# Reordered steps of chunks 1 and 2, another bank for the last logits, second residuals on VectorE, two queues for the last pairs, more constant products

### What is the reference?

```
mod = (silu(c) @ w_mod)                      # per batch: sa, ca, ga, sb, cb, gb
h = layernorm(x) * (1 + ca) + sa             # x: 2 x 1024 x 128
u = h @ W_in.T + b_in
s_t = s_{t-1} * decay + B_p * u_t            # along the 1024 tokens
x = x + ga * (layernorm((C_p * s) @ W_out.T + b_out) * gamma + beta)
h = layernorm(x) * (1 + cb) + sb
logits = (h @ gate_w + gate_b) / 0.9         # 8 experts, the best 2 are kept
p = softmax over the 2 kept logits
out = sum over 2 experts of p_e * (gelu(h @ w1_e + b1_e) @ w2_e + b2_e)
x = x + gb * (layernorm(out) * ln_g + ln_b)
```

### What does the change do?

The order of steps is changed on TensorE (`gate_product(1)` ahead of `w_in_product(2)`, `xn_turn(3)` behind `w_out_product(2)`), ScalarE (`make_hT(3)` behind `make_variance(2)`) and VectorE (`make_x1(2)` ahead of `scan(3)`). The logits of the last chunk go to `ps_rank` and wait for the reading of the rank product, and the second layer of the first tile no longer waits for them. The affine rows and the second residuals go from GpSimd (tiles 25 to 34) to VectorE (tiles 17 and 20 to 27). The last pair load is issued by ScalarE, behind the share diagonals. Sixteen constant products, not five, follow the diagonals on TensorE.

```diff
-AFFINE_AT = 25
-RESIDUAL_AT = AFFINE_AT + 2
+RESIDUAL_AT = 20
...
-        ps_logit = [ps_h[1]] * (CHUNKS - 1) + [ps_y[0]]
+        ps_logit = [ps_h[1]] * (CHUNKS - 1) + [ps_rank]
...
 # SyncE
-            for h in range(SLOTS // TWO):
-                load_pairs((GS + SLOTS) // TWO + h)
+            load_pairs((GS + SLOTS) // TWO)
...
 # GpSimd, in the loop over tiles
                 bring_back(t)
-                if t == AFFINE_AT:
-                    pool.wait_ge(s_gates, 2)
-                    affine_row(1, LN_G, ffn_g)
-                if t == AFFINE_AT + 1:
-                    affine_row(1, LN_B, ffn_b)
-                    pool.wait_ge(s_rowb, 3)
-                if RESIDUAL_AT <= t < RESIDUAL_AT + ALL_SLOTS // TWO:
-                    second_residual(t - RESIDUAL_AT)
...
 # ScalarE
             make_h2T(1)
-            make_hT(3)
             make_rows(1)
             make_variance(2)
+            make_hT(3)
             make_x1T(2)
...
             ins.then_inc(s_shares, 1)
+
+            act.wait_ge(s_back[2], 16 * (BACK_BY[2] - BACK_BY[1]))
+            n = slice(ALL_SLOTS - TWO, ALL_SLOTS)
+            nc.scalar.dma_start(pair[:, n], returned_slots[:, n]).then_inc(s_pair[ALL_SLOTS // TWO - 1], 16)
             for h in range((GS + SLOTS) // TWO, ALL_SLOTS // TWO):
                 deviation_y(h)
...
 # VectorE
-                nc.vector.tensor_tensor(rank_e[:], running[:, 1:], by_pair(inside[:]), ALU.add)
+                nc.vector.tensor_tensor(rank_e[:], running[:, 1:], by_pair(inside[:]), ALU.add).then_inc(s_ranked, 1)
...
+            def affine_rows():
+
+                dve.wait_ge(s_gates, 2)
+                for vec, dst in ((LN_G, ffn_g), (LN_B, ffn_b)):
+                    nc.vector.tensor_tensor(dst[:], gates[:, 1], row[:, vec * D:(vec + 1) * D].unsqueeze(1).to_broadcast(
+                        [P, BATCHES, D]), ALU.mult).then_inc(s_rowb, 1)
+
+            def second_residual(h):
+
+                dve.wait_ge(s_rowb, 3)
+                c, n = h * TWO // SLOTS, slice(h * TWO, (h + 1) * TWO)
+                dve.wait_ge(s_x1n, c + 1)
+                nc.vector.tensor_tensor(x_sb[:, n], x_sb[:, n], on_slots(ffn_b, c, TWO), ALU.add).then_inc(s_res2, 1)
...
             order_pages(0)
+            make_x1(2)
             scan(3)
-            make_x1(2)
             inverse(NORM_X1, 2)
...
                 expert_step(t)
+                if t == (GATE_TURN + 1) * U + 1:
+                    affine_rows()
+                if RESIDUAL_AT <= t < RESIDUAL_AT + ALL_SLOTS // TWO:
+                    second_residual(t - RESIDUAL_AT)
                 combine_beside(t)
...
 # TensorE
                 keep_clock(ps_logit[c], warm)
+                if c == CHUNKS - 1:
+                    pe.wait_ge(s_ranked, c)
...
                 if c == CHUNKS - 1:
-                    pe.wait_ge(s_place, CHUNKS - 1)
+                    pe.wait_ge(s_logits, CHUNKS)
...
             x1_turn(1, 8)
+            gate_product(1)
             w_in_product(2)
-            gate_product(1)
             h2_turn(1, 2)
             rank_product(1)
-            xn_turn(3, 4)
             turn_back(1)
             w_out_product(2, 2)
+            xn_turn(3)
             w_in_product(3)
...
             layer1(0, 1)
-            pe.wait_ge(s_logits, CHUNKS)
             layer2(0, 0)
...
             keep_clock(ps_rank, WARM_LAST)
             pe.wait_ge(s_shares, 1)
-            keep_clock(ps_rank, WARM_TILES)
+            keep_clock(ps_rank, WARM_LAST)
```

More of the change, by code:

```diff
@@ L354, in adaln_block @@
         s_rank = sem("rank_product")
+        s_ranked = sem("rank_product_read")
         s_place = sem("places_ready")
@@ L562, in _ @@
             nc.gpsimd.memset(pad_row[:, P:P + 1].bitcast(U32), NOWHERE).then_inc(s_pad, 1)
[L564 to L568, removed]
             def first_residual(c):
@@ L573, in first_residual @@
                                         ALU.add).then_inc(s_res1, 1)
[L575 to L578, removed]
             nc.gpsimd.affine_select(out=before[:], in_=ones[:], compare_op=ALU.is_gt, fill=0.0, base=0,
@@ L629, in _ @@
             pool.wait_ge(s_bmix, 1)
-            affine_row(0, BETA, mix_b)
+            nc.gpsimd.tensor_tensor(mix_b[:], gates[:, 0], row[:, BETA * D:(BETA + 1) * D].unsqueeze(1).to_broadcast(
+                [P, BATCHES, D]), ALU.mult).then_inc(s_rowb, 1)
             pool.wait_ge(s_rowb, 1)
```

### Where does the old version spend its time?

How to read it: one execution, slowest core, us unless ns; L and a number is a source line. 1 busy time by engine, 2 the same in 40 slices (tenths; PEclk the granted TensorE clock), 3 DMA queues, 4 the chain that set the end, 5 groups by cost and what they waited for, 6 DMA issues and landing times.

```text
span 160.9 us, 4032 instructions
## 1 busy us (share of the span) xinstructions
PE 135.6 (84%) x995; PEld 122.6 (76%) x995; DVE 113.6 (71%) x524; ACT 101.5 (63%) x322; POOL 91.2 (57%) x129
## 2 busy tenths in 40 slices
PE   7999489775997679699999998999999999694370
PEld 5767269563885558599999997999999999693360
DVE  2879478999928879888898345454445469999654
ACT  5450868839532956668676765777777799596210
POOL 8403900057657503577737777777778799966000
PEclk9999969997589999689999999999999999999755
DMA  5999999601211130123322415233321953400631
GB/s 142 270 329 301 308 407 415 205 18 55 71 39 60 59 73 0 55 89 94 92 58 77 110 57 129 81 97 86 107 76 55 255 144 90 128 11 2 195 130 67
DMA packets 20949, 20.26 MB, mean 126 GB/s; under 512 B 2226, under 2 KB 17717, under 8 KB 20928
## 3 DMA queue, kind: packets, MB, share of 16 engines
q1 hardware_dynamic: 18656, 15.55, 32.7%
q0 software_dynamic: 2272, 4.46, 8.2%
HBM read 11.62 MB, written 8.84 MB: 127 GB/s over the span
## 4 chain that ended last, share of the span: by engine, by line
PE 55%; DVE 22%; issue 9%; ACT 5%; DMA 5%; DVEq 1%; POOL 1%; POOLq 0%; ACTq 0%
PE ps_y L1551 19%; PE ps_h L1539 18%; PE ps_y L1415 3%; PE ps_t L1529 3%; DVE mixed L1190 3%; PE ps_h L1614 2%; DVE stats L851 2%; ACT xn L672 2%; DMA send<-returned 2%; DVE x_sb L971 2%; PE ps_h L1444 1%; DMA cols<-in_columns 1%; DMA returned<-y_tiles,back 1%; PE ps_y L1428 1%; DVE moments L856 1%
## 5 line engine op out<-in xcount | busy, mean ns | idle before, releaser
L786 ACT ACTIVATE hid<-ps_h,w_now 128x128 f32<-128x128 f32 x156 | 44.6, 369 | 6.0 <-PE ps_h L1539 4.8
L604 POOL DMA_INDIRECT sorted_rows<-send,place_u x32 | 31.7, 989 | 28.5 <-DVE place_u L1080 18.2
L612 POOL DMA_INDIRECT returned<-y_tiles,back x39 | 39.1, 1003 | 12.2 <-issue 8.2
L1551 PE MATMUL ps_y<-w_all,hid 128*128 x312 | 42.2, 280 | 1.4 <-ACT hid L786 1.4
L1539 PE MATMUL ps_h<-tile_T,w_now 128*128 128x128 f32 x312 | 41.9, 278 | 0.0
L1551 PEld LDWEIGHTS ps_y<-w_all,hid 128*128 128x128 f32 x312 | 38.7, 195 | 1.7 <-issue 1.6
L1539 PEld LDWEIGHTS ps_h<-tile_T,w_now 128*128 128x128 f32 x312 | 38.7, 195 | 0.0
L1172 DVE TENSOR_TENSOR y_tiles<-ps_y,w_all 128x128 f32<-128x128 f32 x39 | 11.2, 286 | 19.1 <-PE ps_y L1551 19.1
L1183 DVE COPY w_now<-w_all 128x516 f32 x39 | 18.4, 471 | 6.8 <-issue 5.5
L777 ACT ACTIVATE tile_T<-ps_t 128x128 f32<-128x128 f32 x39 | 10.9, 279 | 14.7 <-PE ps_t L1529 14.2
L1529 PE MATMUL ps_t<-ident,tile_in 128*128 128x128 f32 x39 | 11.1, 284 | 2.2 <-DMA tile_in<-sorted_rows 1.3
(11 more groups left out here) (216 smaller groups left out, 242.1 us busy)
## 6 DMA issues: line engine op xcount, KB each, us to landing
w_all<-in_weights SPq DMA_DIRECT2D x1, 4112.0 KB, 26.1
sorted_rows<-pad_row SPq DMA_DIRECT2D x1, 2808.0 KB, 15.3
tile_in<-sorted_rows SPq DMA_DIRECT2D x39, 72.0 KB
send<-returned SPq DMA_DIRECT2D x8, 256.0 KB, 3.5
x_sb<-in_x SPq DMA_DIRECT2D x4, 256.0 KB, 5.8
out<-xn SPq DMA_DIRECT2D x3, 256.0 KB, 3.5
returned<-y_tiles,back POOLq DMA_INDIRECT x39, 2.3
w_all<-in_b SPq DMA_DIRECT2D x1, 512.0 KB, 16.6
```

Source lines behind the costliest of these rows:

```text
L604: nc.gpsimd.indirect_dma_start(sorted_rows, bass.IndirectOffsetOnAxis(ap=place_u[:, c, k, t:t + 1], axis=0), send[:, c * SLOTS + t, k], No ...
L612: nc.gpsimd.indirect_dma_start(returned, bass.IndirectOffsetOnAxis(ap=back[:, t:t + 1], axis=0), y_tiles[:, t], None, bounds_check=PLACES ...
L786: ins = nc.scalar.activation(hid[:, k % 2, fb * P:(fb + 1) * P], ps_h[2 * (k % 2) + h][:, i * P:(i + 1) * P], ACT.Gelu, bias=w1_now[:, k % ...
L1551: ins = nc.tensor.matmul(ps_y[k % 2][:, 0:D], hid[:, k % 2, fb * P:(fb + 1) * P], w_flat[:, bass.ds(w + (W2 + fb * D), D)], start=(fb == 0 ...
```

### How fast was the old version?

| what | value |
| --- | --- |
| median of 3 runs | 165.21 us (165.11 to 165.67) |
| the profiled execution's own time | 162.7 us |
| its span | 160.9 us |
| mean granted clock of TensorE | 0.927 |
| TensorE matmul busy | 135.6 us (84%) |
| VectorE busy | 113.6 us (71%) |
| ScalarE busy | 101.5 us (63%) |
| GpSimd busy | 91.2 us (57%) |
| share of the chain that ended last: PE, DVE, issue, ACT, DMA | 55%, 22%, 9%, 5%, 5% |

### What happened to the run time?

The edit saved 1.2% of the run time.

| | before | after |
| --- | --- | --- |
| median of all 20 runs, us | 164.81 (162.71 to 165.96) | 164.41 (160.73 to 165.96) |
| ratio after to before | | 0.988 (95% interval 0.983 to 0.993) |
| profiled execution: own time, us | 162.7 | 164.4 |
| its span, us | 160.9 | 162.5 |
| its mean granted clock | 0.927 | 0.914 |

The times of every kernel here spread over some 2 to 3% with the granted clock; the ratio leaves out the runs more than 1.5% above their kernel's fastest and keeps five of the twenty after the change, so the medians of all runs stand beside it, and the profiled execution after the change, one of those left out, can't be set against that of before by its span. On the 165.21 us of before the ratio makes 163.2 us, inside the forecast range and above its 162.0; the medians of all runs are 0.4 us apart. What follows compares stretches within the traces.

The account below looks back on a forecast made before the run. TensorE was taken to set the pace through the expert tiles, then the last scatter, pair load, combining products and normalisation; 165.2 - 2.0 - 0.6 - 0.6 = 162.0 us, range 160.2 to 163.7 us.

Parts of the forecast that it names:

- residual term: Expert tiles: with residuals on VectorE GpSimd keeps up, last products end 1.3 us earlier, last scatter starts promptly; 2.0 us.
- TensorE's 1.31 us wait for a tile: Late expert tiles: TensorE idles 1.31 us because late scatters hold back a tile; expected to go once GpSimd keeps up.
- follow its result at once: End of the tiles: the last scatter was to start directly after its result; part of the 2.0 us.
- the combining ran slower beside the residuals: Expert tiles: VectorE's combining was said to be slowed while GpSimd did residuals; no separate size given.
- chunk-2 term: Front, chunk 2: make_x1 no longer waits for the scan after chunk 3's W_in product; of a 2 us wait, 0.6 us gained.
- this product would move little: Front: the W_out product of chunk 3, ahead of chunk 2's logits, was to move little, leaving 0.6 us.
- the logits in the rank bank would only fill a wait: Seventeenth tile: moving these logits fills a wait that the dispatch delaying this tile takes back; no gain counted.
- end term: Very end: sixteen constant products may keep the clock, up to 1.6 us; set against possible delays, 0.6 us counted.
- in the way: Very end: at half clock the sixteen constant products would take 3.4 us and delay the products combining the last pairs.
- only the second load would be late: Very end: the second pair's load waits behind ScalarE's share diagonals, about 1.4 us.

Follow-up runs that it names:

- a second set: The whole change run again with no edit, against the kernel before: median 163.84 us of 10 runs, ratio 0.988 (0.982 to 0.994).

### Why was the prediction right in direction and too large in size?

The forecast was a gain of 3.2 us, to 162.0: 2.0 us from the residuals, 0.6 from the new order of chunk 2, 0.6 at the very end. The kernel gained 1.2% (ratio 0.988, interval 0.983 to 0.993), which on 165.2 us is 2.0 us; the medians of all its runs are 0.4 us apart, in a second set 1.3 us. The main cause of the gain is that the residuals, with their affine rows, left GpSimd. With that part alone the kernel took a median of 163.79 us against 165.14 (ratio 0.987, 0.978 to 0.996), and with all of the change but that part 165.24 against 165.38 (0.993, 0.987 to 0.999). The new order with the other bank alone made 1.004 (1.000 to 1.009), the two queues and constant products alone 1.002 (0.997 to 1.008). In the traces, though, the three terms add up to no more than about 0.7 us, from the residuals, with no gain on balance from the other two; where the rest of the gain lies they do not show. The forecast range asked for at least 1.5 us, and that the ratio meets it is in part luck.

**The residual term was mis-sized, and a step of it failed.** The direction of the mechanism was right. In all four traces with residuals on GpSimd the stretch from the last logits to the last scatter is 82.15 to 82.65 us, in the three with residuals on VectorE and the loads in the order of before 81.44 to 81.73. That is about 0.7 us, not 2.0.
- The step that failed is that TensorE's 1.31 us wait for a tile would go. GpSimd's lag was one link of it. Another is the program order of SyncE: the loads of the last two tiles stood behind a wait for the 31st scatter and behind a pair load. With the residuals gone from GpSimd this scatter started 0.84 us after its result instead of 1.84 to 2.41. But from its start to the pair load it then took 2.8 to 3.4 us instead of 2.2 (three traces against four); the DMA engines were busy for 0.21 of that time, against 0.06 to 0.08. That the earlier scatter ran into the loads issued just ahead of it is the likely reason, and not shown by an experiment. In the trace after the change the scatter starts at 132.45 us, the pair load follows at 135.8, the tile is issued at 137.1 and arrives at 139.7: TensorE still waited 0.40 us, in other traces 0.59 and 0.91.
- With the two tile loads put ahead of that wait, beside the residual part, TensorE did not wait there and the stretch was 80.38 us. In a trace that began in the same way, with residuals on GpSimd, it waited 1.36 us and the stretch was 82.19 us. The difference, 1.8 us, is close to the 2.0 us of the forecast. The time of that kernel (median 163.21 us against 165.38, ratio 0.987) can't be told from that of the residual part alone.
- Nor does GpSimd's lag begin at the 31st scatter. The 25th, ahead of all the work that was moved, already started 1.9 to 3.1 us after its result in the four traces; the two affine rows follow the 26th and 27th scatter and the residuals the 28th to 35th, and they kept GpSimd from catching up.
- The last scatter did not follow its result at once either. After the change the last two results come 1.0 us apart, and the scatters start 1.29 us apart; the first of the two starts 0.83 us after its result on an idle GpSimd. From the last expert product to the last scatter it took 1.74 us instead of 1.94.
- That the combining ran slower beside the residuals was right: up to 909 ns in the trace before (1314 in another with residuals on GpSimd), at most 370 ns in the trace after. The Trainium skill says in SBUF — State Buffer, section "Who interferes with whom", that a VectorE instruction with two SBUF inputs contends with a GpSimd instruction that reads SBUF; the trace agrees, 343 ns in the median and up to 909 where an addition on GpSimd overlaps it.

**The chunk-2 term failed.** The forecast saw that the logits of chunk 2 stand behind the W_out product of chunk 3, and the step that failed is that this product would move little. In the trace after the change the W_out product of chunk 2 ended at 46.3 us (before 46.5), so `make_x1` of chunk 2 began only at 47.9; the scan of chunk 3, now behind it, ended at 51.7 us instead of 49.2, and the W_out product of chunk 3 started at 51.8 instead of 50.7. The logits came 1.0 us later in the two traces of the new order in which the first chunks were early, and about 1.0 us earlier in the two in which they were late. On balance the reordering gave nothing. The granted clock moved along with it: where the logits came later it stood at 0.50 for 10.2 us between 35 and 48 us instead of 6.8, where they came earlier for 6.8 us instead of 10.2. What the order does without the clock, and what makes the clock fall at about 35 us in one trace and at 37 to 39 in others, is open. That the logits in the rank bank would only fill a wait was borne out where that wait existed: in the traces with early first chunks the wait for the seventeenth tile grew from 0.77 us to 1.09 and 1.20; in the five others TensorE did not wait for this tile.

**The end term failed in another place than was weighed.** The constant products did lose the clock, as the forecast had counted (it put 3.4 us at half clock; they took 2.76 to 3.40). They were not in the way, because the first pair now landed later. The failed step is that only the second load would be late, behind the share diagonals. Both were issued at the same moment, 150.54 us in the trace after the change, and the first load took 4.24 to 4.63 us in the four traces with two queues, 2.92 to 3.13 us in the four with one. This took back what the pairs' products gained where they ran at full clock (2.05 and 2.16 us instead of 3.80); in the two other traces they ran at half clock (3.79 us) and the end was 1.6 to 1.7 us longer than before. The Trainium skill says in DMA: Bandwidth & Descriptors, section "Issuing engines are not separate DMA queues", that transfers started by different engines run on the same 16 DMA engines and interleave; the loads agree, 2.92 to 3.13 us for the first when issued one after the other and 4.24 us or more together.

What stays open: with all but the residuals the ratio was 0.993 (0.987 to 0.999), though the median of all runs was 165.24 against 165.38. Two of those twelve runs had a mean clock of 0.958, and four of the thirty runs of the whole change 0.953 or more; without the added constant products no recorded mean clock went over 0.940. So a part of the gain may be the clock in some runs; there is no trace of such a run.

### What carries over to other kernels?

When an engine is relieved, follow the whole chain from its work to the stall it causes: here the stall hung on the scatter, on its landing and on the order of loads on one queue, and moving only the first left 0.40 to 0.91 us of a stall of 1.31. Here two equal loads, of which the first is needed first, did better on one queue: 2.92 to 3.13 us for the first, against 4.24 to 4.63 on two. A step moved ahead on one engine pays only if what it is moved ahead of is not needed just as soon by another.

### What did the runs show of the hardware?

An idle GpSimd started a scatter 0.83 us after the result it waited for, a busy one 0.30 us after the scatter before. A scatter took 2.8 to 3.4 us from its start to the instruction that waited for it where the DMA engines were busy for 0.21 of that time, and 2.2 us where they were busy for 0.06 to 0.08. The granted clock fell under the constant products themselves in all four traces that have sixteen of them behind the share diagonals. The products of the pairs ran at full clock where the gap in front of them was 0.21 and 0.44 us and at half where it was 0.85 and 1.27 us; the constant products were shorter in the second pair of traces (2.93 and 2.76 us, against 3.40 and 3.18), so the gap alone is not shown to be the reason.
